# Window attention that loads and stores a pair of windows in one to four transfers, and four stages with their loops written out

### What is the reference?

```python
# x: (16, 32, 32, 128); WS = 8, SS = 4, N = 64 tokens a window
shifted = jnp.roll(x, (-SS, -SS), axis=(1, 2))
win = shifted.reshape(B, H_ // WS, WS, W_ // WS, WS, C).transpose(0, 1, 3, 2, 4, 5).reshape(-1, N, C)
qkv = (win @ qkv_w.T + qkv_bias).reshape(-1, N, 3, NH, hd).transpose(2, 0, 3, 1, 4)
attn = jnp.einsum('bhnd,bhmd->bhnm', _l2n(q), _l2n(k)) * scale + rpb[None]     # and a mask
out = jnp.einsum('bhnm,bhmd->bhnd', softmax(attn), v).transpose(0, 2, 1, 3).reshape(-1, N, C)
out = out @ proj_w.T + proj_b
out = out.reshape(B, H_ // WS, W_ // WS, WS, WS, C).transpose(0, 1, 3, 2, 4, 5).reshape(B, H_, W_, C)
out = jnp.roll(out, (SS, SS), axis=(1, 2))
x = x + _ln(out, norm1_g, norm1_b)
x = x + _ln(gelu(x @ fc1_w.T + fc1_b) @ fc2_w.T + fc2_b, norm2_g, norm2_b)
t = x.reshape(B, H_ * W_, C)
t = t + landmark_attention(_ln_t(t))      # 64 landmarks, a 6-step pseudo-inverse, a convolution of the values
t = t + experts(_ln_t(t))                 # 2 shared experts, 2 of 8 routed ones a token
```

### What was edited?

The 128 tokens of a pair lie on the partitions by row of the image, 16 columns a row, so a transfer takes whole rows of a pair: one where the pair is contiguous in the image's columns, two where the shift wraps it in the columns or in the rows, four where in both. That makes 15 transfers an image each way in place of 40. A pair that wraps (the odd ones) keeps its last 4 columns on partitions 96 to 127. The order by squares that the rest of the stage works in is made by two TensorE transposes that were there before: they write (or read) their PSUM columns in the other order. For an odd pair each of the two is split in two, of 96 and of 32 rows. Besides, the loops of network, landmarks, inverse and mixing (GpSimd, SyncE and all other engines alike) become straight-line code; the last four hunks below are network (mixing has the same line), landmarks, the loads of the landmarks, and inverse.

```diff
-            PIECES = [4] * 6 + [8] * 2
+            PIECES = [1, 2] * 3 + [2, 4]
...
                 img = dram[q.b].rearrange("(y x) c -> y x c", y=HW)
-                wy = q.p // 2
-                for w in range(2):
-                    for ch in range(2):
-                        x0 = (WS * (2 * (q.p % 2) + w) + 4 * ch + SS) % HW
-                        q0 = 64 * w + 32 * ch
-                        if wy < 3:
-                            yield q0, 32, img[8 * wy + SS:8 * wy + SS + 8, x0:x0 + 4, :]
-                        else:
-                            yield q0, 16, img[28:32, x0:x0 + 4, :]
-                            yield q0 + 16, 16, img[0:4, x0:x0 + 4, :]
+                wy, x0 = q.p // 2, 2 * WS * (q.p % 2) + SS
+                for y, ny, y0 in (((0, 8, 8 * wy + SS),) if wy < 3 else ((0, 4, 28), (4, 4, 0))):
+                    for q0, nx, xi in (((16 * y, 16, x0),) if not q.odd else ((12 * y, 12, x0), (96 + 4 * y, 4, 0))):
+                        yield q0, ny * nx, img[y0:y0 + ny, xi:xi + nx, :]
+
+            def to_squares(q, cols):
+                if not q.odd:
+                    yield slice(0, P), cols.rearrange("p (k y x) -> p y k x", k=4, x=4)
+                else:
+                    yield slice(0, 96), cols[:, 0:96].rearrange("p (k y x) -> p y k x", k=3, x=4)
+                    yield slice(96, P), cols[:, 96:P]
+
+            def from_squares(q, cols):
+                if not q.odd:
+                    yield slice(0, P), cols.rearrange("p (y k x) -> p k y x", k=4, x=4)
+                else:
+                    yield slice(0, 96), cols[:, 0:96].rearrange("p (y k x) -> p k y x", k=3, x=4)
+                    yield slice(96, P), cols[:, 96:P]
...
-                            pe.transpose(bank(6)[:, 0:P], on[:, q.odd, :], ident[:]).then_inc(onT_ps.sem, 1)
+                            for r, cols in from_squares(q, bank(6)[:, 0:P]):
+                                i = pe.transpose(cols, on[r, q.odd, :], ident[r, r])
+                            i.then_inc(onT_ps.sem, 1)
...
-                                i = pe.transpose(bank(5)[:, P * a:P * a + P], xw[:, q.p + a, :], ident[:])
+                                for r, cols in to_squares(q + a, bank(5)[:, P * a:P * a + P]):
+                                    i = pe.transpose(cols, xw[r, q.p + a, :], ident[r, r])
...
-                        with eng.Fori(2, TURNS - 1) as g:
+                        for g in range(2, TURNS - 1):
...
-                        with eng.Fori(1, TURNS - 1) as g:
+                        for g in range(1, TURNS - 1):
...
-                        with sp.Fori(1, NB) as b:
+                        for b in range(1, NB):
...
-                        with eng.Fori(1, GROUPS - 1) as g:
+                        for g in range(1, GROUPS - 1):
```

### What did one profiled run look like?

One profiled execution on the slowest core, in us unless ns is written; L12 is line 12 of the kernel. 1 busy time (PEld: TensorE's weight loads), 2 busy tenths in 40 slices (PEclk: granted clock), 3 DMA queues, 4 the chain that ended last, 5 costly groups with the idle time before them and its releaser, 6 DMA issues. The chain is left out here.

```text
span 3510.4 us, 96635 instructions
## 1 busy us (share of the span) xinstructions
PE 3019.1 (86%) x35431; PEld 2244.1 (64%) x35431; DVE 2479.2 (71%) x6382; ACT 1574.2 (45%) x3047; POOL 1292.5 (37%) x1360
## 2 busy tenths in 40 slices
PE   2888888988879979999888888878885699999999
PEld 1666666666557757777778666656664466666776
DVE  2777686767745558888677677776775477777888
ACT  1644444445424423333200333333332477777887
POOL 0444444445433321111000166555556000007776
PEclk9967776667759989999899887887876799999999
DMA  2000000000002210000000011111111344433333
GB/s 93 20 20 21 20 21 20 21 20 21 20 23 73 70 50 25 18 24 18 2 4 3 23 49 47 45 44 47 41 43 48 89 95 97 97 92 97 100 99 91
DMA packets 298394, 162.19 MB, mean 46 GB/s; under 512 B 98300, under 2 KB 289160, under 8 KB 297736
## 3 DMA queue, kind: packets, MB, share of 16 engines
q1 hardware_dynamic: 281608, 123.16, 12.9%
q0 software_dynamic: 16384, 33.59, 3.2%
HBM read 66.74 MB, written 71.30 MB: 39 GB/s over the span
## 5 line engine op out<-in xcount | busy, mean ns | idle before, releaser
L2287 DVE TENSOR_TENSOR e_glo<-e_g,e_ghi 128x512 f16<-128x512 f32 x540 | 375.4, 695 | 170.3 <-ACT e_ghi L2194 162.1
L2189 ACT ACTIVATE e_g<-psum,b 128x512 f32<-128x512 f32 x540 | 371.2, 687 | 182.7 <-PE psum L2343 166.2
L2173 POOL DMA_INDIRECT e_got<-ys_dram,e_idx x256 | 254.2, 993 | 510.4 <-DMA ys_dram<-e_yo 423.2
L2360 PE MATMUL psum<-w2hi,e_ghi 128*128 (+1 forms) x2160 | 395.6, 220 | 8.7 <-DVE e_glo L2287 6.3
L2364 PE MATMUL psum<-w2hi,e_glo 128*128 (+1 forms) x2160 | 390.9, 219 | 0.0
L2362 PE MATMUL psum<-w2lo,e_ghi 128*128 (+1 forms) x2160 | 390.8, 219 | 0.0
L491 POOL TENSOR_TENSOR pT<-pT,rpbx 128x1024 f32<-128x1024 f32 x128 | 302.4, 2363 | 23.9 <-ACT pT L548 23.9
L1723 POOL DMA_INDIRECT xs_dram<-m_xt,m_idxl x256 | 266.2, 1040 | 115.0 <-issue 72.0
L2360 PEld LDWEIGHTS psum<-w2hi,e_ghi 128*128 128x128 f16 x2160 | 211.1, 98 | 117.9 <-issue 46.6
L686 PE MATMUL psum<-vd,pT 128*64 128x18 f32 x4096 | 185.2, 238 | 93.8 <-POOL pT L491 48.9
L686 PEld LDWEIGHTS psum<-vd,pT 128*64 128x64 f32 x4096 | 173.7, 174 | 110.1 <-POOL pT L491 69.7
(11 more groups left out here) (331 smaller groups left out, 7876.6 us busy)
## 6 DMA issues: line engine op xcount, KB each, us to landing
ys_dram<-e_yo SPq DMA_DIRECT2D x71, 256.0 KB
f_xm<-x_dram SPq DMA_DIRECT2D x32, 256.0 KB
mid_dram<-f_xm SPq DMA_DIRECT2D x32, 256.0 KB
l_t<-mid_dram SPq DMA_DIRECT2D x16, 512.0 KB
m_t<-mid_dram SPq DMA_DIRECT2D x16, 512.0 KB
res_dram<-m_rest SPq DMA_DIRECT2D x16, 512.0 KB
e_acc<-res_dram SPq DMA_DIRECT2D x32, 256.0 KB, 3.0
out_dram<-e_acc SPq DMA_DIRECT2D x32, 256.0 KB, 2.2
```

What stands on the lines that cost most here:

```text
L2173: gp.indirect_dma_start(out=got[:, q % 2, k, t, :], out_offset=None, in_=ys, in_offset=bass.IndirectOffsetOnAxis(idx[:, q // 2, i:i + 1], 0))\
L2189: ac.activation(g32[:, c % 4, :], bank(c % 4), ACT.Gelu, bias=bias, scale=1.0 / WSCALE)\
L2287: ve.tensor_tensor(glo[:, c % 4, :], g32[:, c % 4, :], ghi[:, c % 4, :], ALU.subtract)\
L2360: pe.matmul(o, ghi[:, c % 4, g], w2hi[:, e, f, :], start=first and t == 0, stop=False, skip_group_check=True)
```

### How long did it take before?

| what | value |
|---|---|
| median of 3 runs | 3511.69 us (3508.82 to 3511.72) |
| the profiled execution's own time | 3512.22 us |
| its span in the trace | 3510.4 us |
| TensorE busy | 3019.1 us (86%) |
| VectorE busy | 2479.2 us (71%) |
| GpSimd busy | 1292.5 us (37%) |
| granted TensorE clock, mean | 0.859 of full speed |

### What did the forecast say?

The prediction took SyncE's queue to bound attention, with TensorE next; 3512 less 198 us in attention and 13 us from loops gave about 3300 us, 8 times in 10 between 3235 and 3385 us.

### Faster or slower?

The edit saved 2.9% of the run time.

After takes 3411.78 us, median of 4 runs (3387.51 to 3415.95), before 3511.7 us; the ratio is 0.9705, 95% interval 0.966 to 0.975. That is 100 us less, where 212 were forecast, and above the range of 3235 to 3385 us.

The account below looks back on a forecast made before the run.

Parts of the forecast that it names:

- 198 us off in attention: Attention: 128 pairs falling from 7.35 to 5.8 us each would save 198 us.
- the queue of SyncE bound attention: Attention: SyncE issues 80 transfers an image at 0.7 us, 56 us; 30 transfers would need 21 us.
- the pair at 5.8 us: Attention after the change: TensorE sets the pace, 5.8 us a pair in place of 7.35.
- an 11 us stretch at a clock of 0.98: Attention before: two pairs took 11 us, TensorE busy 9.69 us; read as 5.5 us a pair.
- a clock that stays near 0.75: Attention, alternative case: with the clock near 0.75 a pair takes 6.4 us and the kernel about 3375 us.
- the beat at full clock: Attention: 5.5 us a pair, put at 5.8 with 0.2 us for split transposes and with VectorE-GpSimd collisions.
- the written-out loops at 13 us: Network, landmarks, inverse and mixing: straight-line code saves 10 to 15 us over the four stages.
- the 41 and the 47 us of two images in mixing: Mixing: 41 us before the loop at clock 0.96, next image 47 at 0.79; ascribed more to clock than loop.
- The way to a slower time: Attention: issue cost follows rows, 128 rows cost four times 0.7 us, about 3530 us; slower given 0.03.

### Why was the prediction wrong?

The forecast was 3300 us: 198 us off in attention and 13 from the loops. The kernel took 3412 us: the transfers took off 44 us and the loops 52.

**Right: the queue of SyncE bound attention, and fewer, larger transfers free it.** Between 100 and 880 us the queue was issuing for 703 of 780 us before and for 274 after; with 30 transfers an image in place of 80 it has pauses in every beat. The issue cost did not follow the rows: a transfer of 128 rows took 0.63 us, one of 16 or 32 rows before about 0.7 us. With the new transfers alone the kernel took 3463 us, 44 less than before.

**Wrong: the pair at 5.8 us. It measured 6.84 us, and that is the main cause of the miss: TensorE is at half clock about half of the time, and there it sets the pace behind the queue.** The step that failed took an 11 us stretch at a clock of 0.98 as the pace that the stage would hold once SyncE was out of the way. In that stage the clock does not stay up. The trace after alternates between stretches at full clock, 6.07 us a pair, and stretches at 1.2 GHz, where pairs come 7.2 and 9.3 us apart and TensorE is busy 22.3 of 22.8 us. From 100 to 880 us the mean clock is 0.76; before, on a paced queue, it was 0.73. The Trainium skill, TensorE: Matmul & The Clock Gate, section "What's actually happening", names two states of the clock, 1.2 and 2.4 GHz. The windows at 0.50 and 1.00 agree.

Before, the row to read was TensorE busy 48 of 59 us at a clock of 0.71. It says that at that clock TensorE could give back 11 us an image at most, 176 us over 16 images, even if it never paused again; the forecast of 198 us needed a higher clock too. And it is a mean over both kinds of stretch: from 468 to 494 us TensorE was already busy 25.5 of 26 us, at half clock, so that no freer queue could make that stretch shorter. In the end TensorE's busy time in attention was 818 us before and 813 after, and 47 of the 52 us that the stage lost are pauses of TensorE, 150 us before (968 - 818) and 103 after (916 - 813). The pair before was a little off too: 7.35 us came from one image, and the stage had 7.24, so about 14 of the 198 us were not there to save.

The prediction also said what would come of a clock that stays near 0.75: 6.4 us a pair and 3375 us. The clock was 0.76, and this missed as well, because it let TensorE work without a pause. TensorE's work was 6.2 us a pair (busy 704.6 of 780 us, at 6.84 us a pair), but the pauses lie in the stretches at full clock, where it is busy 10.17 of 12.14 us, and those at half clock have none to give.

Four runs show that the clock, and not the full-clock beat alone, carries the loss. Two made that beat shorter: with seven eighths of GpSimd's multiplication left out pairs at full clock came 5.3 to 5.9 us apart, with its addition of the input moved behind the multiplication 5.7 to 5.9 us. Both kernels took as long as the changed one, 3409 and 3410 us: what the shorter beats gave was lost again in more time at half clock, at mean clocks of 0.73 and 0.68. Two gave TensorE more to do, matmuls whose result nothing uses: two a beat raised the clock to 0.86 and cost 34 us; three raised it to 0.98 and cost nothing, 3409 us, although TensorE then worked about 1.2 us a beat for nothing. These matmuls also ended a collision of VectorE and GpSimd (told below; VectorE's busy time in attention fell from 653 to 559 and 550 us), but the first two runs had shortened the beat at full clock without gaining time. A stage that takes the same time with that much more work was losing it to the clock. If the clock stayed at full speed without such work, an estimate from the 6.07 us beat is 128 * (6.84 - 6.07) = about 100 us less.

Why the clock falls stays open. TensorE's pauses alone don't account for it: in stretches at full clock it was busy 31.6 and 31.8 of 37 us in the two kernels with shorter beats (from 551.5 and from 467 us), more than the 49.3 of 60 us in the changed kernel (from 322 us), and their clock was lower.

**Half right: the beat at full clock.** It was put at 5.5 us and, with collisions of VectorE and GpSimd, at 5.8; it was 6.07, since the two engines fell into a circle: in these beats VectorE's addition waited for the end of GpSimd's 2.35 us multiplication (1.95 us in place of 0.34 to 0.51), and GpSimd then waited 2.5 us for VectorE's statistics. Of the miss of 1.04 us a pair this is about a quarter.

**Wrong: the written-out loops at 13 us.** They brought 52 us: 3463 us with the loops, 3412 without. In the profiled executions mixing gives most of it, 791 to 741 us, then inverse (221 to 211) and landmarks (441 to 433). The step that failed put the 41 and the 47 us of two images in mixing down to the clock rather than to the loop and took that for a reason to give the loop nothing. Of the 50 us in mixing 43 are indeed TensorE's own time at a higher clock (0.80 to 0.85), and 7 are shorter pauses. That loops bring the clock down there is argued from the two executions with loops (791 and 794 us, 0.80) and six without (738 to 774 us, 0.81 to 0.86); it was not tried by itself, and one without loops also ran at 0.81, so the share of chance in mixing stays open.

**The way to a slower time**, an issue cost that grows with the rows, did not come about.

### What carries over to other kernels?

When a full queue holds a stage, the next limit is not the engine's work at the clock of its best stretch. Read busy time and granted clock over the whole stage, price the stretches at full and at half clock apart, with the pauses of each, and don't forecast a higher clock from a short stretch that had it. Where the clock goes up and down, taking work off the other engines can leave the time where it was: compare the mean clock first. And in a stage of several engines, price a loop by a run, not by one image outside it.

### What was not expected of the hardware?

- Work that nothing uses can cost no time: three idle matmuls of 128x192 a beat took TensorE's mean clock from 0.76 to 0.98 between 100 and 880 us and left the kernel at 3409 us; with two it was 0.86 and 3446 us.
- With shorter beats at full clock the mean clock was lower (0.73 and 0.68 in place of 0.76), and attention took 906 and 936 us in place of 916.
- A queue's issue took 0.63 us for a transfer of 128 rows and about 0.7 us for one of 16 or 32 rows: the number of transfers counted, not their size.
- The same code of mixing took 738 to 774 us in six executions, with the clock between 0.86 and 0.81.
